# A state-space scan kernel: SyncE issues the B load of the next two states ahead of the C load of these two

## What was changed

The B and the C load become two functions. SyncE now issues B of group g and then C of group g - 1, before the transfers that go with g; across the end of a tile, B of the next tile's first group goes ahead of C of this tile's last. The number of loads, their sizes and every wait of each load stay as they were.

```diff
-            def load_bc(u, g):
+            def load_ring(u, g, w):
+                rep, loaded, used = ((brep, q_bload, q_drv), (crep, q_cload, q_prod))[w]
                 q = g * RGRP
                 j, c, n = q // NQ, q // NS % 2, q % NS
                 r = g % NGRP
-                if q % NQ == 0:
+                if q % NQ == 0 and w == 0:
                     sp.wait_ge(p_bcst, 16 * (2 * u + j + 1))
                     sp.sem_inc(q_turn, 1)
-                for rep, loaded, used, w in ((brep, q_bload, q_drv, 0), (crep, q_cload, q_prod, 1)):
-                    if not (isinstance(u, int) and u == 0 and q < RING):
-                        sp.wait_ge(used, u * (2 * NQ) + (q - RING + RGRP))
-                    sp.dma_start(...).then_inc(loaded[r], 16)
+                if not (isinstance(u, int) and u == 0 and q < RING):
+                    sp.wait_ge(used, u * (2 * NQ) + (q - RING + RGRP))
+                sp.dma_start(...).then_inc(loaded[r], 16)
...
             def turn(b, t, v):
                 for g in range(whole):
-                    load_bc(v + 1, g)
+                    if g:
+                        load_b(v + 1, g)
+                        load_c(v + 1, g - 1)
+                    else:
+                        load_b(v + 1, 0)
+                        load_c(v, whole - 1)
                     beside(v + 1, g)
                     if g == late:
                         store_out(b, t, v)
...
             for g in range(whole):
-                load_bc(0, g)
+                load_b(0, g)
+                if g:
+                    load_c(0, g - 1)
                 beside(0, g)
...
             turn(NB - 1, UPB - 2, NU - 2)
+            load_c(NU - 1, whole - 1)
             store_out(NB - 1, UPB - 1, NU - 1)
```

More of the change, by code:

```diff
@@ L294, in load_bc, with load_b, load_c @@
                 r = g % NGRP
-                if q % NQ == 0:
+                if q % NQ == 0 and w == 0:
                     sp.wait_ge(p_bcst, 16 * (2 * u + j + 1))
                     sp.sem_inc(q_turn, 1)
-                for rep, loaded, used, w in ((brep, q_bload, q_drv, 0), (crep, q_cload, q_prod, 1)):
-                    if not (isinstance(u, int) and u == 0 and q < RING):
-                        sp.wait_ge(used, u * (2 * NQ) + (q - RING + RGRP))
-                    sp.dma_start(rep[:, r * RGRP:(r + 1) * RGRP, :].rearrange("p r t -> p (r t)"),
-                                 bcd[j, c, w, n:n + RGRP, :].rearrange("(a r) t -> a (r t)", a=1).to_broadcast(
-                                     [P, RGRP * T])).then_inc(loaded[r], 16)
+                if not (isinstance(u, int) and u == 0 and q < RING):
+                    sp.wait_ge(used, u * (2 * NQ) + (q - RING + RGRP))
+                sp.dma_start(rep[:, r * RGRP:(r + 1) * RGRP, :].rearrange("p r t -> p (r t)"),
+                             bcd[j, c, w, n:n + RGRP, :].rearrange("(a r) t -> a (r t)", a=1).to_broadcast(
+                                 [P, RGRP * T])).then_inc(loaded[r], 16)
+            def load_b(u, g):
+                load_ring(u, g, 0)
+            def load_c(u, g):
+                load_ring(u, g, 1)
             def store_out(b, t, u):
```

## The program it belongs to

```python
a = jnp.exp(dt[..., None] * A)
bx = dt[..., None] * Bm[:, :, None, :] * xc[..., None]

def step(h, inp):
    a_t, b_t, c_t = inp
    h = a_t * h + b_t
    y = jnp.einsum('bdn,bn->bd', h, c_t)
    return (h, y)
_, ys = lax.scan(step, h0, ...)          # over L = 128 * 128 positions, 16 states n
y = jnp.swapaxes(ys, 0, 1) + xc * D_par
```

## The kernel as it stood

| what | value |
|---|---|
| time, median of 3 runs | 17482.93 us (17482.34 to 17488.95) |
| the profiled execution's own time | 17497.52 us |
| its span | 17496.0 us |
| VectorE busy | 16748.0 us (96%) |
| TensorE matmul busy | 15152.8 us (87%) |
| GpSimd busy | 13684.8 us (78%) |
| ScalarE busy | 12367.2 us (71%) |
| loads of B and C | 8192 of 512 KB, median 5.5 us from issue to landing |
| mean busy share of the DMA engines in the scan stage | 8 tenths |
| SyncE waiting at line 301 (the loads) for a GpSimd product | 11488.0 us in 4092 waits |
| SyncE waiting at line 301 for a VectorE drive | 236.8 us in 618 waits |

### Profiler output for the unedited kernel

One profiled execution on the slowest core, in us unless ns is written; L12 is line 12 of the kernel. 1 busy time (PEld: TensorE's weight loads), 2 busy tenths in 40 slices (PEclk: granted clock), 3 DMA queues, 4 the chain that ended last, 5 costly groups with the idle time before them and its releaser, 6 DMA issues.

```text
span 17496.0 us, 198937 instructions
## 1 busy us (share of the span) xinstructions
PE 15152.8 (87%) x33842; PEld 5676.7 (32%) x33842; DVE 16748.0 (96%) x18597; ACT 12367.2 (71%) x16724; POOL 13684.8 (78%) x14673
## 2 busy tenths in 40 slices
PE   1776889999988989889888988899989998999888
PEld 0332333333333333333333333333333333333333
DVE  8887999999999999999999999999999999999999
ACT  0112777777777777777777777777777777777776
POOL 0001888888888888888888888888888888888887
PEclk9898888889888888998988899898898889888898
DMA  4333888888888888888888888888888888888887
GB/s 174 111 116 121 293 291 293 288 295 293 290 292 289 291 288 296 291 294 291 293 291 290 292 291 295 289 293 291 294 291 291 291 290 295 292 292 289 291 293 262
DMA packets 1353751, 4807.98 MB, mean 275 GB/s; under 512 B 157016, under 2 KB 157536, under 8 KB 1337312
## 3 DMA queue, kind: packets, MB, share of 16 engines
q1 hardware_dynamic: 1317856, 4673.21, 78.7%
q0 software_dynamic: 35840, 134.23, 3.0%
HBM read 4571.69 MB, written 167.77 MB: 271 GB/s over the span
## 4 chain that ended last, share of the span: by engine, by line
PE 26%; DVE 22%; issue 20%; POOL 16%; ACT 14%; DMA 1%; DVEq 1%; POOLq 0%; ACTq 0%; SPq 0%
POOL arena L419 13%; DVE arena L1123 12%; PE PS L877 12%; ACT arena L657 5%; DVE arena L1075 4%; PE PS L799 2%; PE PS L772 2%; PE PS L874 2%; DVE PS L1114 2%; ACT xn L559 1%; PE PS L847 1%; POOL rlu L425 1%; PE PS L854 1%; ACT vab L569 1%; PE PS L807 1%
## 5 line engine op out<-in xcount | busy, mean ns | idle before, releaser
L419 POOL TENSOR_TENSOR arena<-arena 128x512 f32<-128x512 f32 x8192 | 10550.8, 1292 | 1045.5 <-DVE arena L1123 996.6
L1123 DVE TENSOR_TENSOR_SCAN arena<-arena,init,PS 128x512 f32<-128x512 f32 x8192 | 10415.7, 1271 | 0.0
L877 PE MATMUL PS<-arena,ident 128*128 128x512 f32 x16384 | 8231.1, 639 | 3.5 <-POOL arena L419 3.2
L657 ACT ACTIVATE arena<-dt,aneg 128x512 f32<-128x512 f32 x8192 | 5457.4, 713 | 590.9 <-DVE arena L1123 568.5
L1114 DVE TENSOR_TENSOR PS<-arena,PS 128x512 f32<-128x512 f32 x8192 | 5547.0, 677 | 294.1 <-DMA arena<-bc_scratch 177.4
L877 PEld LDWEIGHTS PS<-arena,ident 128*128 128x128 f32 x16384 | 3216.7, 204 | 4877.0 <-issue 3771.0
L413 POOL TENSOR_TENSOR init<-arena,keepc 128x2 f32<-128x2 f32 x4096 | 777.8, 190 | 943.4 <-DVE arena L1123 941.9
L840 PE MATMUL PS<-yn,wfc 64*128 64x512 f32 x1536 | 759.2, 853 | 677.2 <-POOL yn L448 677.2
L393 POOL DMA_DIRECT2D x_scratch<-arena x64 | 48.4, 756 | 1587.5 <-DVEq L1079 1536.5
L753 PE MATMUL PS<-arena,dgw 128*128 128x512 f32 x2048 | 941.4, 620 | 322.4 <-DVE dgw L1061 177.7
L799 PE MATMUL PS<-xn,wconv 128*128 128x512 f32 x2048 | 990.1, 606 | 123.2 <-ACT vab L569 123.2
(11 more groups left out here) (159 smaller groups left out, 14419.4 us busy)
## 6 DMA issues: line engine op xcount, KB each, us to landing
arena<-bc_scratch SPq DMA_DIRECT2D x8192, 512.0 KB, 5.5
xn<-xn SPq DMA_DIRECT2D x512, 128.5 KB, 4.5
arena<-in_x SPq DMA_DIRECT2D x64, 1024.0 KB, 4.7
x_scratch<-arena POOLq DMA_DIRECT2D x64, 1024.0 KB, 4.6
xl<-x_scratch SPq DMA_DIRECT2D x128, 512.0 KB, 7.3
fin<-x_scratch POOLq DMA_DIRECT2D x128, 512.0 KB, 9.8
out_y<-fin SPq DMA_DIRECT2D x128, 512.0 KB, 6.1
arena<-in_x SPq DMA_DIRECT2D x48, 1152.0 KB, 5.0
```

The source lines that it names most:

```text
L419: pool.tensor_tensor(prod[:, r, :], hst[:, r, :], crep[:, q % RING, :], ALU.mult).then_inc(q_prod, 1)
L657: act.activation(decay[:, q % DEEP, :], dt[:, j, c * T:(c + 1) * T], ACT.Exp, scale=aneg[:, n:n + 1]).then_inc(q_exp, 1)
L877: pe.matmul(PS[:, Y_BANK, :], ident[:, :], prod[:, q % DEEP, :], start=False, stop=(n == NS - 1), skip_group_check=True).then_inc(q_sum, 1)
L1123: dve.tensor_tensor_scan(hst[:, q % DEEP, :], decay[:, q % DEEP, :], PS[:, drive_bank(q), :], init[:, q:q + 1], ALU.mult, ALU.add).then_in ...
```

## A guess before measuring

VectorE, alternating drives and scans, was taken to set the pace. Its two waits a tile would fall from 2.37 to about 1.75 us, 79 us over 127 tiles, shaded to 63: 17,420 us, range 17,335 to 17,490.

## On the chip

The edit hardly moved the run time (-0.16%).

| | before | after |
|---|---|---|
| time, median | 17483.87 us (22 runs, 17474.64 to 17510.37) | 17458.14 us (22 runs, 17456.26 to 17460.17) |
| span of the profiled execution | 17496.0 us | 17456.1 us |
| one tile, gate to gate, mean of 127 | 123.18 us (122.02 to 125.75) | 122.89 us (122.42 to 124.37) |
| wait for a B load, a tile | 1.38 us | none |
| wait at the gate, a tile | 0.94 us | 1.65 us |

The ratio is 0.9984 (95% interval 0.9978 to 0.9990): 26 us faster, against the 63 us forecast. The time lies inside the stated range, but the forecast had put its largest chance, 0.66, on a gain of over 0.2%; what came, a gain of about 0.15%, is in the outcome that it gave 0.27. The tile rows are read from the timeline of VectorE over the whole scan stage; in the kernel after, nearly every tile is 122.88 us long, and the times of its runs lie within 4 us of each other.

What follows compares the result with a forecast made beforehand.

Steps and rivals of the forecast that it cites:

- Which wait the change removes: VectorE's wait for the B load of states 30 and 31: load goes out 5 us or more earlier, removing nearly all 177.4 us.
- That C loads, now behind one more B load, cost nothing: C loads keep their own wait, nothing added for GpSimd; the opposite case had GpSimd wait 0.5 us a tile, 17,547 us.
- That the gate takes part of it back: At VectorE's gate, line 1131: with VectorE early, a TensorE and ScalarE chain ends last, so not all the gain reaches the end.
- the two waits of a tile then sum to about 1.75 us, against 2.37 now, so 0.62 x 127 = 79 us: B-load plus gate wait per tile on VectorE, average 1.40 + 0.97 now; the fall was counted as time, shaded to 63 us.
- the one tile from which its sum was read: Short tile whose gate waited 1.01 us and B load 0.67, together 1.68; basis for the forecast sum of about 1.75 us.

## Review

### Why the prediction was right in direction and too large in size

**Which wait the change removes: right.** The prediction said that a B load stood behind a C load that waits for a late GpSimd product, and that the new order would remove nearly all of VectorE's 177.4 us of B waits. Not one is left. With only this one pair of loads swapped (B of states 30 and 31 ahead of C of 28 and 29), in the otherwise old order, the kernel took 17461.97 us against 17458.14 us with all of them swapped, so the cause lies at this one place of the tile.

**That C loads, now behind one more B load, cost nothing: right.** GpSimd shows no wait for a load in the kernel after.

**That the gate takes part of it back: right, and it is the main cause of the small gain.** The gate is the VectorE instruction that reads a sum of TensorE once the states of a chunk are done; a tile is counted here from one gate to the next. VectorE cannot pass it before a chain on TensorE and ScalarE (output projection, last activation, first projections of the next tile, convolution) has let that sum through. The rows below are the chain of waits of the kernel after, in order of time (start, length, what), for the tile whose gates start at 9630.74 and 9753.62 us. After the ScalarE copy at 9681.73, 51 us behind the gate, it is on TensorE and ScalarE without a break up to the gate:

```profile
9679.81 1.26 DVE arena L1137
...
9681.73 1.01 ACT vab L583
...
9723.42 2.07 PE PS L861 x2
...
9727.50 5.91 PE PS L891 x10
9733.40 1.87 PE PS L868 x8
9735.27 1.01 PE PS L872 x4
9736.28 4.49 PE PS L891 x10
9740.77 3.45 PE PS L879 x8
...
9746.28 0.77 ACT fin L659
...
9747.07 1.28 ACT L662
```

The table load of line 662 is followed by two decays, the copy of line 583 and the convolution, and then by the sum that the gate reads. Nowhere between 9681.73 us and the gate does the chain wait for VectorE. The B wait sat at 104 us of the tile, inside this stretch, so the chain doesn't end sooner when VectorE comes early from there. Before the change, a tile lasted as long as the later of this chain and of VectorE's own work: in the timeline of before, the 49 of 127 tiles over 122.95 us are those with B waits of 1.4 us and more, and 37 of them are 121.54 us plus the B wait long, within 0.02 us (a wait of 1.94 us gave a tile of 123.49 us, one of 2.55 us 124.08 us). In the other 12 the gate waited 1.6 us in place of 0.71, which made them 0.4 to 0.9 us longer than that, for a reason that no run shows. The lengths of the 49 exceed 122.88 us by 55 us in all. In the other tiles the B wait cost less than the gate took back, and 47 of them were shorter than 122.8 us, by 16 us in all. After the change nearly every tile has 122.88 us: 55 - 16 = 39 us, against the 40 us between the two spans. So of 177.4 us only about 55 stood above the length at which the chain now holds the tile.

**The size: 63 us forecast, 26 measured.** The step that failed is the term "the two waits of a tile then sum to about 1.75 us, against 2.37 now, so 0.62 x 127 = 79 us", shaded to 63. The sum of the waits came out as put (212.5 / 127 = 1.67 us), but a tile became only 0.29 us shorter, not 0.62, and the two spans lie 40 us apart. (The other 14 us are the base: the waits were read in an execution of 17497.52 us and subtracted from a median of 17482.93 us; the kernel before varies by 36 us from run to run, the kernel after by 4.) What failed is to take the difference of two sums of waits as a difference of time, as if VectorE's work between them stayed the same. Per tile: the B wait gave 1.38 us and about 0.11 us of restarting behind it (the instructions behind a wait of 1.95 us came 2.06 us later); the gate took back 0.71 us (0.94 to 1.65), and the du product ahead of state 32 (VectorE's dt x x, made once for every 16 states) took about 0.5 us more, since it met GpSimd at work; -1.49 + 0.71 + 0.5 = -0.28 us, against -0.29 measured. The longer du product appears in no row of waits.

**It is not a second loss, though, and the waits came out as put by luck.** With a copy of dt in place of this product, and so one SBUF source in place of two, it took 0.67 in place of 1.17 us, and the gate's wait grew from 1.68 to 2.16 us at an unchanged tile of 122.88 us (17451.94 us). Without the meeting with GpSimd, which the forecast did not have, the waits of a tile would have summed to 2.16 us, as they did in that run, and not to 1.75. What the forecast had too short is the chain: 0.62 us off the mean tile of 123.18 is 122.56 us, near the 122.51 us of the one tile from which its sum was read. In the 52 tiles of before that the chain set (B wait under 1.4 us, gate wait over 0.75) the length was 122.17 to 122.95 us, 122.71 on average. Now it is 122.88 us in 120 of 127 tiles. So of the 0.33 us a tile that the forecast missed, about 0.15 are the choice of the tile, and 0.17 are a chain that the change left longer.

The longer part lies where TensorE's clock returns. In the tile of 122.51 us ten matmuls of line 877 (now 891) took 5.58 us, and in one of after 6.11 us; the chain ahead of them was 0.17 us shorter after the change. The windows of core 0 over this stretch, before and after (us, then the busy time of TensorE, its weight loads, VectorE, ScalarE and GpSimd, the granted TensorE clock as a share of full speed, DMA share, GB/s):

```profile
9746.80:9750.70 3.90, 3.81 (x4) 1.33 (x5) 3.90 (x5) 1.72 (x4) 3.90 (x5) 0.50 0.72 252
9750.70:9756.30 5.60, 5.60 (x13) 2.18 (x11) 5.60 (x8) 4.66 (x7) 5.60 (x7) 0.79 0.66 183
```

```profile
9723.40:9727.30 3.90, 3.88 (x5) 1.34 (x6) 3.90 (x5) 1.75 (x3) 3.90 (x5) 0.50 0.78 217
9727.30:9733.30 6.00, 6.00 (x11) 2.29 (x9) 6.00 (x8) 4.59 (x7) 6.00 (x7) 0.72 0.88 299
```

In both, TensorE had paused for GpSimd (2.5 us) and then for ScalarE (2.2 us before and 3.2 us after, ahead of line 847, now 861) and runs at the lower of its two levels, 0.50 or 1.2 GHz; the clock returns to 2.4 GHz inside the second window, where it averaged 0.79 before and 0.72 after. Counted from the start of line 847 or 861 it returned 6.1 us later before and 7.2 us later after; 1.06 us more at half speed are 0.53 us of work, which is the whole difference between 5.58 and 6.11 us. This goes for the other tiles too: of the 52 tiles of before that the chain set, the 12 in which the clock returned within 6.5 us of that start were 122.45 us long on average, the 25 in which it took over 7.0 us 122.86 us. After the change it takes 7.2 us in nearly every tile. Why it now always comes at this late moment was not tested.

**What stands behind the gate.** With half of the output projection left out, the chain was shorter and the gate's wait fell from 212.5 to 37.9 us, but the time stayed (17456.76 us): VectorE, early, met three GpSimd instructions in a row, and the du product ahead of state 32 took 3.6 us in most tiles, which were then 123.4 to 123.5 us long. With the copy of dt in place of this product as well, the kernel took 17282.10 us. So two limits hold the tile, the gate's chain at 122.88 us and the meeting with GpSimd close behind it.

### What to carry to other kernels

A wait that returns in each round is worth only what it stands above the next limit of that round. Plot the round's length against the wait: here the length moved with it only in rounds where the wait was above 1.4 us, which was 49 of 127. Take the difference of rounds, not that of sums of waits: an engine can also wait inside an instruction, so compare the durations of equal instructions in both traces. And when two single experiments each show nothing, run both together before either cause is dropped.

### What the runs showed of the hardware

A VectorE product with two SBUF sources, of 0.67 us alone, took 1.17 to 3.6 us when it started while GpSimd ran instructions without a pause, and the trace has it as busy, with no releaser. Where it started 0.16 us ahead of the GpSimd product, it took 0.68 us and the GpSimd product 1.63 in place of 1.25. In one case it got in between two GpSimd products, and the second was lengthened (2.96 us for two in place of 2.5); in another, GpSimd's next instruction came first, though the VectorE product had started 1.76 us before it, and the product had to let it pass. A drive with one source in PSUM, or a copy with one source, stayed at 0.67 to 0.70 us at the same place. An edit that only makes VectorE earlier can so make the kernel slower: with the gate one state later the full change took 17581.23 in place of 17458.14 us.
